# Batches of 15 windows in two one-hot buffers instead of ten in three, with the feature slots at other places

**Profiler page.** One profiled execution on the slowest core, in us unless ns is written; L12 is line 12 of the kernel. 1 busy time (PEld: TensorE's weight loads), 2 busy tenths in 40 slices (PEclk: granted clock), 3 DMA queues, 4 the chain that ended last, 5 costly groups with the idle time before them and its releaser, 6 DMA issues.

```text
span 1103.9 us, 17732 instructions
## 1 busy us (share of the span) xinstructions
PE 916.3 (83%) x7339; PEld 591.3 (54%) x7340; DVE 518.6 (47%) x1161; ACT 306.0 (28%) x589; POOL 42.5 (4%) x46
## 2 busy tenths in 40 slices
PE   0360898988876898898898799999699999599997
PEld 0250767777773777777344355554345554344454
DVE  4779969789673987968035401122401112500001
ACT  1561525253440535344223211112211111400000
POOL 2542000000000000000000000000000000000000
PEclk9995999899987989998899899999899999699999
DMA  5440276665826557582960053432052405446862
GB/s 162 144 126 19 66 288 155 226 206 175 266 68 262 145 205 231 161 270 66 382 260 1 1 209 112 195 132 105 1 209 105 163 1 232 186 171 260 340 274 59
DMA packets 134329, 183.22 MB, mean 166 GB/s; under 512 B 108526, under 2 KB 119247, under 8 KB 122594
## 3 DMA queue, kind: packets, MB, share of 16 engines
q1 hardware_dynamic: 129672, 175.67, 45.2%
q0 software_dynamic: 1008, 3.54, 1.0%
q10 hardware_dynamic: 3562, 2.80, 0.9%
HBM read 117.16 MB, written 64.83 MB: 165 GB/s over the span
## 4 chain that ended last, share of the span: by engine, by line
PE 61%; DVE 27%; issue 4%; ACT 4%; ACTq 2%; DVEq 1%; SPq 1%; DMA 0%
PE psum L1227 19%; PE psum L1310 12%; PE psum L1205 9%; DVE area L836 8%; DVE area L833 4%; DVE area L831 3%; PE psum L1250 3%; PE psum L1251 3%; PE psum L1146 2%; DVE area L844 2%; DVE sumE L857 2%; PE psum L1133 2%; PE psum L1240 2%; PE psum L1241 2%; PE psum L1254 1%
## 5 line engine op out<-in xcount | busy, mean ns | idle before, releaser
L1133 PE MATMUL psum<-area 128*128 128x150 bf16 x1050 | 166.3, 240 | 77.1 <-DVE area L836 64.0
L1227 PE MATMUL psum<-area,hp 128*128 128x450 f16 x1050 | 208.6, 360 | 5.3 <-DVE hp L1043 5.3
L1227 PEld LDWEIGHTS psum<-area,hp 128*128 128x128 bf16 x1050 | 103.7, 99 | 110.6 <-issue 12.3
L1135 PE MATMUL psum<-area 128*128 128x75 bf16 x1050 | 161.1, 203 | 0.1
L1134 PE MATMUL psum<-area 128*128 128x75 bf16 x1050 | 161.0, 203 | 0.0
L1133 PEld LDWEIGHTS psum<-area 128*128 128x128 bf16 x1050 | 107.0, 102 | 89.9 <-DVE area L836 32.9
L836 DVE TENSOR_TENSOR area<-area 128x760 bf16<-128x760 bf16 x315 | 154.7, 545 | 0.0
L624 ACT ACTIVATE area<-psum 128x450 f16<-128x450 f32 x175 | 96.7, 552 | 160.6 <-PE psum L1135 160.3
L1310 PE MATMUL psum<-area,firstAgg 128*128 128x450 f32 x350 | 135.8, 549 | 6.2 <-ACT firstAgg L583 6.2
L1007 DVE SCALAR_TENSOR_TENSOR area<-psum,bgate,area 128x450 f32<-128x450 f32 x21 | 14.4, 685 | 207.2 <-ACT area L657 207.2
L1146 PE MATMUL psum<-area,x_all 128*65 128x32 f32 x1568 | 107.9, 230 | 0.0
(11 more groups left out here) (192 smaller groups left out, 768.8 us busy)
## 6 DMA issues: line engine op xcount, KB each, us to landing
w_dram<-area SPq DMA_DIRECT2D x35, 1125.0 KB, 16.1
area<-c_dram SPq DMA_DIRECT2D x14, 2812.5 KB, 9.5
area<-w_dram SPq DMA_DIRECT2D x7, 5625.0 KB, 16.2
x_all<-in_edge_attr SPq DMA_DIRECT2D x196, 128.0 KB, 2.9
c_dram<-area SPq DMA_DIRECT2D x7, 2812.5 KB, 9.3
rec_dram<-area SPq DMA_DIRECT2D x1, 2240.0 KB, 9.1
out<-x_all SPq DMA_DIRECT2D x6, 256.0 KB
area<-in_dst SPq DMA_DIRECT2D x2, 384.0 KB
```

Source lines behind the costliest of these rows:

```text
L1133: nc.tensor.matmul(ps, lo, K[:, 0:2, :], start=True, stop=False)
L1135: last = nc.tensor.matmul(ps[:, 1, :], lo, K[:, 3, :], start=False, stop=True)
L1227: last = nc.tensor.matmul(psP[J % 2][:, 0:HALF], hp[q][:, s, :], strmC[n % 3][:, s, :], start=s == 0 and q == 0, stop=s == HI - 1 and q == 2)
```

**Timings so far.**

| | before |
|---|---|
| median of three runs | 1105.61 us (1103.61 to 1105.66) |
| the profiled execution, its own time | 1106.12 us |
| its span in the profile | 1103.9 us |
| PE (TensorE) busy | 916.3 us, 83% |
| DVE (VectorE) busy | 518.6 us, 47% |
| ACT (ScalarE) busy | 306.0 us, 28% |
| one-hots of the windows on DVE (three groups) | 154.7 + 85.7 + 57.4 us |
| chain that ended last | PE 61%, DVE 27% |

**Task.**

```python
h = jnp.maximum(_layernorm(x, axis=-1), 0.0)
for k in range(3):
    msg = jnp.concatenate([h[dst], h[src], e, cond_e], -1) @ U_W[k].T + U_b[k]
    agg = jax.ops.segment_sum(msg, dst, num_segments=n_nodes)
    h = gru_cell(agg, h, Wih[k], Whh[k], bih[k], bhh[k])
x = x + h
h = jnp.maximum(_layernorm(x, axis=-1), 0.0)
w = norm * jnp.exp(-(relu(lam) + 1e-4) * dt)
return x + jax.ops.segment_sum(h[src] * w[:, None], dst, num_segments=n_nodes)
```

**Patch.** The batch has 15 windows and the ring two buffers, so that the two buffers hold 30 windows, as the three did. The slots stand after other batches of a part, and a slot's adds follow two batches after its place. The table of VectorE's small bookkeeping (`row_tables`) is made after batch `RING - 1`, which is again the thirtieth window.

```diff
-EB = 10
+EB = 15
...
-RING = 3
+RING = 2
...
-SLOT_AFTER = (2, 4, 6, 8, 10, 12, 14)
-ADD_LATER = 4
+SLOT_AFTER = (1, 3, 4, 5, 7, 8, 9)
+ADD_LATER = 2
```

**After the run.** The edit cost 0.8% of the run time.

The kernel with batches of 15 took 1113.71 us (median of five runs, 1112.70 to 1117.85) against 1105.61 us before (1103.61 to 1105.67, also five runs in the end): a ratio of 1.008, with a 95% interval of 1.0063 to 1.0097. It is slower by 8.1 us. The spans of the two profiles differ by as much, 1103.9 and 1112.0 us.

A forecast was written before the change was run, and what follows sets the result against it. VectorE was taken to pace the kernel until about 540 us. Savings of 1.4 + 1.0 less 1.0, 1.1 and 0.1 gave 0.2 us at six seams, plus 1.7 less 1.0 first: about 2 us, 1103.4 us (1098.0 to 1108.5).

The forecast's parts named there:

- The step that failed: Two batches with slots in a row, TensorE against VectorE: claimed to fit with hardly any slack, 0.1 us lost.
- Its strongest rival: With two buffers, VectorE stands 0.4 us for windows in some 14 pairs of slots: 1109 us; slower had chance 0.23.
- VectorE's saving: On VectorE's path, eight batches of 15 (3.73 us each) take 29.8 us where twelve of ten took 31.2: 1.4 us less.
- a slot's add that now falls into idle time: At the seam, the slots' new places move one add of 1.04 us into VectorE's idle stretch.
- The later restart: Behind a seam's product, VectorE restarts after 18 windows instead of 12: 1.1 us lost.
- The tail: At a part's end, TensorE has five more windows, 0.7 us, and the third pair waits 0.3 us for ScalarE.

**Why the prediction was wrong.**

The forecast was 1103.4 us, about 2 us faster (its terms add up to 1.9 us, which would be 1103.7); measured were 1113.71 us, 8.1 us slower, outside the range that ended at 1108.5.

**The main cause.** VectorE's lead over TensorE, the windows that it has made and TensorE has not yet done, has become too short. VectorE builds the one-hots that TensorE multiplies, and in the kernel after it waited 8.5 us for TensorE inside the parts: eleven times, 7.3 us in all, before the one-hot of a slot (a block of 32 small matmuls that sums edge features), and once, 1.3 us, for windows. In the kernel before it waited for nothing there. The rest about cancels: the change saves VectorE 15.5 us of work, and the seams between parts give 15.9 us back (7.8 by later restarts of VectorE behind a part's product, 8.1 by longer tails, the time from a part's last one-hot to its product). With three quarters of the slots' matmuls left out of both kernels, the waits were gone and the change was worth 3.1 us (1100.46 against 1103.52 us), with longer tail and later restart still in it.

**The step that failed** was that two neighbouring batches with slots fit with hardly any slack, at 0.1 us lost a part. Its sum, 2.1 to 2.4 + 2.05 us on TensorE against 3.73 + 0.60 us on VectorE, holds at full clock: no wait was found there. But every part of the kernel after has a stretch at a granted clock of 0.50, and all twelve waits fall in such a stretch or within 3 us behind one. A slot that ran wholly in one took 3.70 us and not 2.05, one that ran partly in it 2.1 to 2.7 us, and the windows were slower too. Slow slots alone are not it: the kernel before had four slots of 3.65 to 3.71 us, the kernel after only two. There, slots stood two batches apart, and by the buffers VectorE could begin a batch while TensorE still had 16 to 20 made windows to do; now it may begin with 12 or 15 left, and neighbouring batches have slots. So the delay reaches VectorE: 0.4 to 0.5 us where the slow stretch is short, 1.6 us where it covers a whole slot. The forecast took its durations from full-clock rows alone.

Its strongest rival was a stall of 0.4 us in each of 14 pairs of slots, 1109 us. The kind was right, a slot or a low clock that holds TensorE up until VectorE stands; but the rival had VectorE waiting for windows, which happened once, and not for the slots' own two buffers, and it had no price for a long slow stretch. Its 5.6 us against the measured 8.5 is near in part by luck. Even with it the forecast would have been 4.7 us short: the waits cost more, and so did the tails and the restarts.

What is not shown is how the blame divides: batch size, number of buffers and the slots' places were never changed one at a time, so which of them shortened the lead most is open.

**VectorE's saving** was right in kind: a batch of 15 takes VectorE 3.7 us, forecast 3.73. An operation of 760 elements took 545 ns and one of 1140 took 744 ns, so half as many elements again cost 1.37 times the time. With a slot's add that now falls into idle time, 2.4 us were forecast for an ordinary part; over seven parts 15.5 us were measured, 2.2 each, and 2.4 where most of the slots' matmuls were left out. This is what the Trainium skill, "VectorE: DVE Perf Modes", section on the TRN2 errata, says of a fixed latency per instruction: one large tile pays it once, many small ones pay it each. The trace agrees.

**The later restart** was forecast at 1.1 us for each of six seams and measured at 1.25 to 1.36 us, 7.8 us in all. It was shown by itself: the kernel before with only this wait raised from 12 to 18 windows took 1112.26 us, 6.1 us more than the unchanged kernel in runs beside it.

**The tail** was forecast to grow by 1.0 us a part. It grew by 1.1 us in ordinary parts, and by 2.5 us in the second, where the slot of the batch before had begun at low clock and still ran when the last one-hot was ready: 8.1 us over six parts. Making the part's last batch in two pieces on VectorE, so that TensorE had less left to do, did not lower the time (1113.90 us).

**Why no rearrangement cured it.** With TensorE's slots moved to the windows where the kernel before has them, VectorE's order unchanged, waits for slots were gone, but VectorE waited 9.4 us for windows instead and the kernel took 1117.21 us. A wait in the profile names the semaphore that came last, not the shortage; the shortage is VectorE's lead over TensorE.

What stays open is what the clock's part in it is worth. The change does bring more half-clock time: the mean granted clock of the whole execution was 0.923 to 0.928 in five runs of the kernel after and 0.935 to 0.952 in twenty runs of the kernel before. In the kernel before the time did not follow it (1102.18 us at 0.940, 1107.07 us at 0.951). In the second part the granted clock was low in one stretch before (about 193 to 200 us) and in two after (about 174 to 177 and 194 to 205 us). Each follows a stretch in which TensorE had run short bursts and waited for VectorE; the longest such wait there was 1.59 us before and is 2.64 us after, since TensorE has to wait longer for a batch of 15 to be made. The Trainium skill, "TensorE: Matmul & The Clock Gate", section "HAM oscillation", describes a kernel whose short bursts of matmuls, with waits for DMA of 3 to 5 us between them, fall back to the half clock again and again. The trace agrees in the order of events; the waits measured here were shorter. No run here held the clock fixed, so this share is argued and not shown.

**What to carry to other kernels.**

Fewer, larger batches save an engine's fixed cost per operation, but at every seam where producer and consumer take turns they lengthen both the last piece's run and the first piece's wait; price these as terms of their own, from the rows at a seam, and also what rounding to the consumer's group (six windows here, so 18 for 15) adds. The same total of buffered work in fewer buffers is a shorter lead, as a buffer is given back only when it is all used. Where two engines fit by 0.1 us at full clock, check the fit again with the durations that the slow stretches of the same trace show: here 3.70 us for a slot instead of 2.05.

**What the runs showed of the hardware that was not expected.**

Between 130 and 540 us TensorE's granted clock was at 0.50 once or twice in nearly every part in these two kernels, for 3.4 to 10.2 us at a time (17.1 and 13.7 us around the fourth part's product), although the engine was busy without a gap for most of that time; a slot of 32 matmuls took 3.70 us there and 2.05 us at full clock. Taking three quarters of the slots' matmuls out, which leaves TensorE more idle, lowered the mean clock over 60 to 540 us from 0.91 to 0.86 in the kernel before and from 0.89 to 0.87 in the kernel after. Yet the kernel after became faster by 13.3 us, and the kernel before did not become slower (1.7 us faster, within the noise). The other way round, the kernel before with only the later restart had a higher mean clock, 0.93 against 0.91, and was 6.1 us slower. In these kernels what the low clock costs goes by the slack around it, and not by how long it lasts.
